# Attention heads: scores by 32-row products, then computed again transposed, with the maximum carried in spare rows

## The edit

Scores are made in full float32 from rows of one head alone: each head has its 16 rows of queries and keys at the start of a group of 32 partitions, and a product contracts over those 32. The three products for each expert become sixteen of 128x128, and the mask's four stay. The rows 16 to 19 of a group are 1 in the keys. When the maxima of a sequence are known, TensorE turns the table of negated maxima, and VectorE adds them to the queries, in row 16 + e for expert e. Four products of 32 rows by 512 columns then give the scores a second time, keys by queries, with the maximum already taken off. ScalarE's exponentials of those go straight to the place where the turned weights were copied, and GpSimd sets the masked ones to zero. The turning of the exponentials, the copies by VectorE, the high and low parts and the spreading of keys are gone. The lists of steps of each engine are put in another order, and the normalisation of the output comes one iteration later.

```diff
-        KZ = sb("KZ", [P, 2, 2 * BANK], F32R)
-        qs = sb("qs", [P, 2, NE * P], F32R)
+        KP = sb("KP", [P, 2, 2 * P])
+        qs = sb("qs", [P, 2, NE * P])
+        Qn = sb("Qn", [P, NE * P])
...
         def heads_pool(pool):
-            def spread_keys(b, par, n):
...
+            def causal(b, par, n, g):
+                pool.wait_ge(sem("exp2_done"), b * 4 + g - 3)
+                if n != 1 or g:
+                    pool.wait_ge(sem("causal_begun"), b * 4 + g - 4)
+                pool.tensor_tensor(own2[:, 0:1], own1[:, :], ones[:, :], ALU.mult).then_inc(sem("causal_begun"), 1)
+                part = PT[:, 1 - par, g, :].rearrange("p (e s) -> p e s", e=NE)
+                pool.affine_select(out=part, in_=part, compare_op=ALU.is_ge, fill=0.0, base=0,
+                                   pattern=[[0, NE], [1, P]], channel_multiplier=-1).then_inc(sem("causal_done"), 1)
...
+                if has(n, 1, NT + 1):
+                    for g in (0, 1):
+                        causal(b, par, n, g)
+                if par == 0 and has(n, 0, NT - 2):
+                    stage_sxT(p + 1)
+                if has(n, 1, NT + 1):
+                    for g in (2, 3):
+                        causal(b, par, n, g)
...
         def heads_pe(pe):
+            def scores_T(b, m, n, g):
+                par, z = m % 2, m // 2
+                if g >= 2:
+                    pe.wait_ge(sem("exp2_done"), b * 4 + g - 5)
+                pe.matmul(ps[:, 4 + g % 2, :], KP[rows_of_head(g), z if par else 1 - z, (1 - par) * P:(2 - par) * P],
+                          Qn[rows_of_head(g), :], start=True, stop=True).then_inc(sem("ST_done"), 1)
...
-                        for i in range(2):
-                            pe.matmul(ps[:, e, :], qs[:, par, e * P:(e + 1) * P],
-                                      KZ[:, par, i * BANK:(i + 1) * BANK], start=i == 0, stop=False)
-                        pe.matmul(ps[:, e, :], ident_bf[:, :], masked[:, :, :].rearrange("p n t -> p (n t)"),
-                                  start=False, stop=True).then_inc(sem("S_done"), 1)
...
+                if has(n, 1, NT + 1):
+                    pe.wait_ge(sem("max_done"), b * 4)
+                    if n is None or n >= 2:
+                        pe.wait_ge(sem("exp2_done"), b * 4 - 4)
+                    pe.transpose(ps[:, 5, 0:P], negmax[:, :], ident[:, :]).then_inc(sem("nm_T"), 1)
+                if has(n, 0):
+                    pe.wait_ge(sem("q_out"), b + 1)
+                    pe.wait_ge(sem("k_out"), p + 1)
+                    for e in range(NE):
+                        for g in range(NH):
+                            pe.matmul(ps[:, g, e * P:(e + 1) * P], qs[rows_of_head(g), par, e * P:(e + 1) * P],
+                                      KP[rows_of_head(g), z, par * P:(par + 1) * P], start=True, stop=False,
+                                      skip_group_check=True)
+                if has(n, 1, NT + 1):
+                    pe.wait_ge(sem("Qn_ready"), b)
+                    for g in (0, 1):
+                        scores_T(b, m, n, g)
+                if has(n, 0):
+                    for g in range(NH):
+                        pe.matmul(ps[:, g, :], ident_bf[:, :], masked[:, :, :].rearrange("p n t -> p (n t)"),
+                                  start=False, stop=True, skip_group_check=True).then_inc(sem("S_done"), 1)
+                if has(n, 0, NT - 1):
...
+                    project_q(b + 1, 1 - par)
+                if has(n, 2, NT + 2):
+                    pe.wait_ge(sem("causal_done"), b * 4 - 4)
...
+                    for g in range(NH):
+                        last = pe.matmul(ps[32 * g:32 * g + 32, 6, :], vs[:, (m // 2 + 1) % 2, par, g, :],
+                                         PT[:, par, g, :], start=True, stop=True)
+                    last.then_inc(sem("AV_done"), 1)
+                if has(n, 1, NT + 1):
+                    for g in (2, 3):
+                        scores_T(b, m, n, g)
+                if has(n, 3, NT + 3):
...
+                    for c in range(2):
+                        last = pe.transpose(ps[:, 7, c * P:(c + 1) * P], Ost[:, (m + 1) % 2, c * P:(c + 1) * P],
+                                            ident[:, :])
+                    last.then_inc(sem("OT_done"), 1)
+                if has(n, 2, NT + 2):
+                    pe.wait_ge(sem("AT_out"), b - 1)
+                    for g in range(NE):
+                        last = pe.transpose(ps[:, 6, g * P:(g + 1) * P], ATs[:, g * P:(g + 1) * P], ident[:, :])
+                    last.then_inc(sem("ATt_done"), 1)
+                if has(n, 3, NT + 3):
+                    pe.wait_ge(sem("OT_out"), b - 2)
+                    for c in range(2):
+                        last = pe.matmul(ps[:, 7, 256:256 + NH * NE], OTs[:, c * P:(c + 1) * P], wT_gate[c],
+                                         start=c == 0, stop=c == 1)
+                    last.then_inc(sem("gl_done"), 1)
+                if has(n, 0, NT - 2):
+                    if n is None or n >= 3:
+                        pe.wait_ge(sem("gl_out"), b - 2)
...
+                    if par == 1:
                         project_v(p + 1)
+                    else:
                         project_k(p + 1)
...
         def heads_act(act):
-                act.activation(kf, ps[:, 7, 0:2 * P], ACT.Copy)
-                act.activation(kh[:, :], ps[:, 7, 0:2 * P], ACT.Copy).then_inc(sem("k_out"), 1)
+                act.activation(KP[:, z, :], ps[:, 7, 0:2 * P], ACT.Identity, bias=own1[:, :]).then_inc(sem("k_out"), 1)
...
-                act.activation(qs[:, par, :], ps[:, 7, :], ACT.Copy, scale=float(D) ** 0.5)
-                act.activation(qf[:, par, :], ps[C:P, 7, :], ACT.Copy, scale=float(D) ** 0.5).then_inc(sem("q_out"), 1)
+                act.activation(qs[:, par, :], ps[:, 7, :], ACT.Copy, scale=float(D) ** 0.5).then_inc(sem("q_out"), 1)
...
+            def exponentials_T(b, par, n, g):
+                act.wait_ge(sem("ST_done"), b * 4 + g - 3)
+                if n is None or n >= 3:
+                    act.wait_ge(sem("AV_done"), b - 2)
+                act.activation(PT[:, 1 - par, g, :], ps[:, 4 + g % 2, :], ACT.Exp).then_inc(sem("exp2_done"), 1)
...
+                if has(n, 1, NT + 1):
+                    for g in (0, 1):
+                        exponentials_T(b, par, n, g)
+                if has(n, 0, NT - 1):
+                    q_out(b + 1, 1 - par)
...
+                if has(n, 2, NT + 2):
+                    act.wait_ge(sem("AV_done"), b - 1)
+                    act.activation(ATs[:, :], ps[:, 6, :], ACT.Copy).then_inc(sem("AT_out"), 1)
+                if has(n, 1, NT + 1):
+                    for g in (2, 3):
+                        exponentials_T(b, par, n, g)
+                if has(n, 3, NT + 3):
+                    act.wait_ge(sem("OT_done"), b - 2)
+                    act.activation(OTs[:, :], ps[:, 7, 0:2 * P], ACT.Copy).then_inc(sem("OT_out"), 1)
+                    act.wait_ge(sem("gl_done"), b - 2)
+                    act.activation(GL4[:, (m + 1) % 4, :], ps[:, 7, 256:256 + NH * NE], ACT.Copy).then_inc(sem("gl_out"), 1)
...
         def heads_dve(dve, ch):
-            def k_split(p):
...
-            def q_split(b, par):
...
+            def shifted_q(b, par):
+                dve.wait_ge(sem("nm_T"), b)
+                dve.wait_ge(sem("q_out"), b)
+                for e in range(NE):
+                    cs = slice(e * P, (e + 1) * P)
+                    last = dve.scalar_tensor_tensor(Qn[:, cs], ps[:, 5, 0:P], own_e[:, e:e + 1], qs[:, 1 - par, cs],
+                                                    ALU.mult, ALU.add)
+                last.then_inc(sem("Qn_ready"), 1)
...
-                        dve.tensor_copy(PT[:, (m + 1) % 2, e, :], ps[:, 4 + e % 2, :]).then_inc(sem("PT_out"), 1)
...
+                if has(n, 0):
+                    for g in range(NH):
+                        dve.wait_ge(sem("S_done"), b * 4 + g + 1)
+                        dve.tensor_reduce(negmax[:, 2 * D * g + D:2 * D * g + D + NE],
+                                          ps[:, g, :].rearrange("p (e t) -> p e t", t=P), AX.X,
+                                          ALU.max, negate=True).then_inc(sem("max_done"), 1)
```

More of the change, by code:

```diff
@@ L131, in tower @@
         masked = sb("masked", [P, NH, P], BF16)
-        own_rows = sb("own_rows", [P, 2 * NH])
-        own_head = sb("own_head", [P, NH])
+        own4 = sb("own4", [P, NH, NE])
+        own_e = sb("own_e", [P, NE])
+        own2 = sb("own2", [P, 2])
+        own1 = sb("own1", [P, 1])
+        negmax = sb("negmax", [P, P])
         WCOL = {"hl": 0, "wq0": 128, "wq1": 320, "wq2": 512, "wq3": 704, "wk": 896, "wv": 1088, "fc1": 1216,
@@ L156, in tower @@
         sxT = R1[:, 0:TP]
-        Pb = R1[:, 2048:4096].rearrange("p (e n) -> p e n", e=NE)
         PT = R1[:, 4096:8192].rearrange("p (z e n) -> p z e n", z=2, e=NE)
@@ L177, in tower @@
         fg = sb("fg", [P, NT * NH])
```

(147 more changed lines are left out.)

35 lines of the change are left out of this document (removed).

## The computation

```python
sx = jnp.einsum('bsh,ndh->bnsd', x, hl_w) + hl_b[None, :, None, :]
q = jnp.einsum('bnsd,neod->bneso', sx, wq)
k = jnp.einsum('bnsd,nod->bnso', sx, wk)
v = jnp.einsum('bnsd,nod->bnso', sx, wv)
causal = jnp.where(jnp.tril(jnp.ones((s, s), bool)), 0.0, -jnp.inf)
scores = jnp.einsum('bnesd,bntd->bnest', q, k) * d ** 0.5 + causal
att = jax.nn.softmax(scores, axis=-1)
qkv = jnp.einsum('bnest,bntd->bnesd', att, v)
...
gs = jax.nn.softmax(jnp.einsum('bnsf,nef->bnse', out, gate_w) + gate_b[None, :, None, :], axis=-1)
mixed = jnp.einsum('bnsed,bnse->bnsd', out.reshape(b, nh, s, ne, d), gs)
```

## Baseline

| | |
|---|---|
| time before, median of 3 runs | 923.75 us (922.81 to 928.53) |
| profiled execution, its own time / its span | 923.81 / 921.7 us |
| busy over the span: TensorE, VectorE, ScalarE, GpSimd | 701.5 (76%), 750.3 (81%), 554.5 (60%), 311.2 (34%) us |
| chain that ended last, share of the span | TensorE 55%, VectorE 26%, issue 7%, ScalarE 6%, GpSimd 4% |
| busy in each 20 us between 380 and 640 us: TensorE | 18.6 to 19.9 us |
| the same: VectorE / ScalarE / GpSimd | 18.4 to 19.3 / 14.9 to 17.6 / 5.1 to 13.3 us |
| granted TensorE clock between 380 and 640 us | 1.00 of full speed |

### One profiled run, no edit

The page is one execution under the profiler, slowest core; times in us unless marked ns, Lnnn a source line. Parts: engine busy times, 40 slices in busy tenths (PEclk is TensorE's granted clock), DMA queues, the critical chain, the costliest instruction groups (busy, mean ns, idle before and its releaser), DMA issues.

```text
span 921.7 us, 12141 instructions
## 1 busy us (share of the span) xinstructions
PE 701.5 (76%) x3726; PEld 410.2 (45%) x3757; DVE 750.3 (81%) x1188; ACT 554.5 (60%) x1260; POOL 311.2 (34%) x319
## 2 busy tenths in 40 slices
PE   0374989899999954999999999998284141296998
PEld 0332435344444442666766766765154121233443
DVE  0356798998899886799999999998766899966797
ACT  0273788798888833887887887886232295265100
POOL 7777872000000011236356356353106333330000
PEclk9997999999999987999999999999585575597999
DMA  2232220000000001000000000000000000000011
GB/s 21 23 21 20 19 19 2 1 1 1 1 1 0 0 5 42 1 2 1 0 0 0 0 1 0 0 1 1 0 1 0 0 0 0 1 0 1 1 23 23
DMA packets 18341, 5.37 MB, mean 6 GB/s; under 512 B 16352, under 2 KB 17280, under 8 KB 18304
## 3 DMA queue, kind: packets, MB, share of 16 engines
q0 software_dynamic: 3072, 2.50, 3.3%
q1 hardware_dynamic: 15232, 2.41, 1.5%
HBM read 3.84 MB, written 1.05 MB: 5 GB/s over the span
## 4 chain that ended last, share of the span: by engine, by line
PE 55%; DVE 26%; issue 7%; ACT 6%; POOL 4%; DMA 0%; DVEq 0%; ACTq 0%; POOLq 0%
PE ps L702 9%; PE ps L1542 5%; PE ps L694 5%; PE ps L695 5%; PE ps L974 5%; PE ps L953 4%; PE ps L929 3%; PE ps L994 3%; DVE R L631 3%; PE ps L1402 2%; ACT R L1086 2%; POOL R L2160 2%; PE ps L1397 2%; PE ps L955 1%; PE ps L1019 1%
## 5 line engine op out<-in xcount | busy, mean ns | idle before, releaser
L631 DVE TENSOR_TENSOR R<-R 128x1024 f16<-128x1024 f32 x128 | 156.2, 1225 | 29.2 <-ACT R L590 26.6
L1086 ACT ACTIVATE R<-ps,R 128x128 f32<-128x128 f32 x512 | 146.7, 381 | 13.5 <-PE ps L974 8.6
L702 PE MATMUL ps<-R,F 128*128 128x512 f16 x512 | 131.1, 379 | 6.4 <-DVE R L631 6.3
L590 ACT ACTIVATE R<-ps 128x1024 f32<-128x1024 f32 x128 | 129.9, 1022 | 1.7 <-PE ps L695 1.1
L694 PE MATMUL ps<-R 128*128 128x512 f16 x256 | 99.6, 389 | 7.1 <-ACT R L590 4.5
L695 PE MATMUL ps<-R 128*128 128x512 f16 x256 | 99.4, 388 | 0.0
L1170 DVE COPY R<-ps 128x512 f32<-128x512 f32 x128 | 87.6, 685 | 7.1 <-PE ps L974 6.2
L953 PE MATMUL ps<-KZ,qs 128*128 128x512 f32 x256 | 92.4, 443 | 0.2 <-DVE qs L1129 0.2
L1160 DVE TENSOR_REDUCE R<-ps 128x4 f32<-128x512 f32 x128 | 87.2, 682 | 5.4 <-PE ps L955 3.5
L974 PE MATMUL ps<-ident,R 128*128 128x128 f32 x512 | 77.6, 274 | 9.1 <-DVE R L1170 7.2
L589 ACT ACTIVATE R<-ps 128x1024 f16<-128x1024 f32 x64 | 65.5, 1023 | 28.7 <-PE ps L695 27.9
(11 more groups left out here) (355 smaller groups left out, 1495.1 us busy)
## 6 DMA issues: line engine op xcount, KB each, us to landing
out_dram<-h SPq DMA_DIRECT2D x3, 256.0 KB, 2.3
R<-L_tok_fourier_table_dram,idx POOLq DMA_INDIRECT x32, 3.3
R<-in_L_ffn_wq_dram SPq DMA_DIRECT2D x32, 1.0 KB
R<-n_L_tok_visit_table_dram,idx POOLq DMA_INDIRECT x32, 3.1
R<-in_L_tok_emb_table_dram,idx POOLq DMA_INDIRECT x32, 3.4
F<-in_L_ffn_Wd_dram SPq DMA_DIRECT2D x2, 256.0 KB
R<-in_L_ffn_fc_w_dram SPq DMA_DIRECT2D x16, 1.0 KB
cols<-in_L_ffn_fc_b_dram SPq DMA_DIRECT2D x16, 0.1 KB
```

What stands on the lines that cost most here:

```text
L590: act.activation(e32[:, u, :].rearrange("p (b n) -> p b n", b=2), s_in, ACT.Exp, scale=1.0 / FSCALE ** 2, accum_out=racc[:, bass.ds(j, 1), ...
L631: dve.tensor_tensor(el[:, u, :], e32[:, u, :], eh[:, u, :], ALU.subtract).then_inc(sem("e_split"), 1)
L702: pe.matmul(ps[:, ACC[k] + c, :], F4[:, bass.ds(j, 1), C:3 * C].rearrange("p t c -> p (t c)"), part[:, u, c * BANK:(c + 1) * BANK], start= ...
L1086: last = act.activation(Pb[:, e, g * P:(g + 1) * P], ps[:, e, g * P:(g + 1) * P], ACT.Exp, bias=negmax[:, e, g:g + 1])
```

## Expected

The prediction took the heads as the bound, paced by TensorE's order: a new chain of 9.1 us a sequence against 8.35 us, about +24 us in 32 sequences, with a slightly shorter start, gave 946 us, range 905 to 1015.

## Timing with the edit

Run time went up by 7.5%.

The changed kernel takes 993.02 us (median of 4 runs, 991.47 to 998.95) against 923.30 us: a ratio of 1.0752 (95% interval 1.0715 to 1.0789), slower by 70 us. These are lines of the profile's page of the kernel after; the third is the granted TensorE clock in 40 slices, in tenths of full speed, and behind it stand groups of instructions (busy us, mean ns of one, idle before and what ended it).

A forecast was written before the change was run, and what follows sets the result against it.

The forecast's parts named there:

- the direction: Whole kernel: slower by over 1% at chance 0.68, within 1% at 0.15, faster by over 1% at 0.17.
- the loop through the engines: In each sequence of the heads, a chain through four engines, each late step waiting for the one before: 9.1 us.
- The pace of before: Heads of the kernel before: 32 sequences starting from 368.1 to 635.3 us, so about 8.35 us each.
- The difference of 0.75 us a sequence: Heads: the new 9.1 us sequence against the old pace, about +24 us in 32 sequences.
- 32-row products side by side: Sixteen small scores fit beneath VectorE's 1.1 us steps if row groups run together; otherwise 2 to 3 us more a sequence.
- left with room: In the heads, VectorE loses copies and splits and has spare time, as GpSimd and ScalarE do; no size given.
- TensorE at full clock: Heads: step durations came from rows of the kernel before; the sum has no term for a lower clock.
- the way to the other side: Heads: late steps overlap better, the lighter TensorE list near 7.3 us sets the pace; about 893 us, faster chance 0.17.

## Afterwards

### Why the prediction was right in its direction and wrong in its size

**The main cause.** The forecast was 946 us, some 23 us slower than before; the measurement is 993 us, 70 us slower. The change replaces work that overlapped by a loop through TensorE, VectorE and ScalarE in every sequence. The order in which each engine's list runs puts waits into that loop, and with them TensorE's granted clock falls. An edit of order alone shows it: VectorE's copies of the turned tokens and its shift of the gate logits were put behind the shifted queries (the queries with the maxima added), and the gate chain (turned output, gate logits and their copies), which stood behind the last two exponentials, was moved ahead of them and in between. The kernel then took 937.2 us instead of 993.0 us: 56 us come back with the same instructions, and 10 us are left against the kernel before that ran beside it (927.3 us). The mean granted clock from 380 to 600 us rose from 0.90 to 0.99, so a part of the 56 us is the clock's. VectorE's edit alone gave 972.3 us, the gate chain's alone 961.3 us.

**What the forecast was short of.** It was 47 us short, and two terms stand at nothing in its sum: a late VectorE and a lower clock. With VectorE's steps put behind, 20.8 us came back; with the clock held at 1.00 by products that nobody reads, put into TensorE's waits, 18.2 us, after what these products cost. With both the kernel took 961.2 us, 31.8 us less, and the added products cost about 11 us (an estimate: some 0.35 us in each of 32 sequences). So the two terms come to about 43 of the 47 us.

**Right: the direction, and the loop through the engines.** The forecast counted the chain from the maxima to the next maxima, with two exponentials, a copy, the gate logits, another copy and a projection at its end, at 9.1 us a sequence. With VectorE's steps put behind, an iteration with a value projection takes 9.19 us where the clock does not fall. With a key projection, 8.95 us pass up to that projection at full clock (507.20 to 516.15 us in the changed kernel), and it and the turning behind it take another 0.66 us (540.63 to 541.29 us), where 0.35 us was forecast. That makes 9.4 us on average (estimated from these rows). The pace of before was also put too low, 8.35 us from the first and last score product, where four sequences in steady state take 34.6 us, 8.65 us each. The difference of 0.75 us a sequence, some 24 us in 32 sequences, came out as forecast; that it did so this closely is luck, since both paces were 0.3 us too low.

**Right: 32-row products side by side.** The sixteen small score products were forecast to fit beneath VectorE's shifted queries. They do: 32 records from 507.40 us take 1.17 us at full clock, and the shifted queries end at 508.64 us. Four records of the second scores (the scores made again, keys by queries) take 1.13 us, where two second scores were forecast at 0.9 and 1.06 us. Eight records of the query projection, with the same 128 columns over 128 rows, take 1.05 us, so four times the records cost hardly more. The Trainium skill, "TensorEngine Tiling (Array Packing)", section "Key Properties", says that different tiles can load weights and multiply in parallel. These records agree.

**Wrong: VectorE "left with room".** VectorE has room, 20.5 us busy in 44.3, but its list is in order, and the copies of the turned tokens were left ahead of the shifted queries. In every second sequence they wait for ScalarE's copy of the new keys, the last step of an iteration, and the second scores start 2.51 or 3.21 us after the turning of the maxima instead of 1.49 us: 1.0 and 1.7 us late in each group of four sequences. Putting the copies behind gave 20.8 us. The forecast looked for waits in TensorE's order alone, and did not follow the steps of VectorE's list across the end of an iteration.

**Wrong: TensorE at full clock.** Every duration of the sum was read at a granted clock of 1.00, as the heads had before. After the change the clock falls to half, 1.2 of 2.4 GHz, in every group of four sequences, and its mean over the 44.3 us of such a group is 0.88: sixteen small products take 2.07 us instead of 1.17, and the slowest of the four iterations takes 12.8 us at a mean clock of 0.73. TensorE now has gaps in every iteration, such as 1.13 us ahead of the second scores at 499.50 us and 0.64 and 0.35 us in the gate chain at 515.18 and 516.15 us, just before a fall. With products that nobody reads put into such gaps the clock stayed at 1.00 and the kernel took 974.8 us, 18 us less for more work. The products of 32 rows are the same there, so they alone do not bring the clock down. The Trainium skill, "TensorE: Matmul & The Clock Gate", Part 1, puts it as "the default state is throttled, and activity releases the throttle". The run with the added products agrees.

**Wrong: the way to the other side.** A pace of 7.3 us by a lighter TensorE list was named, for 893 us. With both edits of order TensorE is busy 207 of 220 us at a clock of 0.99, and a sequence still takes 8.9 us. Its list is no lighter than it was: about 8.4 us busy a sequence, against 8.3 us before (estimated from 207 and 212 busy us of 220 and from the two paces). Four pairs of score products (two products for each expert) and sixteen turns go, but sixteen small products, four second scores, a turning and more changes of array form come.

**What stays open.** The terms are not cleanly apart: VectorE's edit gives 20.8 us alone and 13.6 us beside the added products. Which gap brings the clock down was not separated: its mean from 380 to 600 us stayed at 0.90 with VectorE's edit alone, was 0.95 with the gate chain's alone and 0.99 with both. Of the 10 us that are left with both edits of order, 4.8 us in 240 us are waits of the key projection for tokens that GpSimd copies late; the rest was not separated.

### What to carry to other kernels

Where a change puts a new round trip between engines into a software pipeline, write down for one iteration what each engine's list has ahead of every step of that round trip, the tail of the iteration before included; a step on an engine with room can still be late, by 20.8 us in all here. Take durations at the granted clock that the new schedule will leave, not at that of the old one: here gaps on TensorE were paid twice, as waits and as a lower clock. And an engine's freed time is worth nothing while the chain that sets the pace does not run through its work: VectorE was busy 90.6 us less here, and the kernel was slower.

### What the runs showed of the hardware that was not expected

TensorE's granted clock fell to half again and again, at nearly the same places of each group of four sequences, though the longest wait recorded for TensorE between 400 and 680 us is 1.8 us. With two 512-column products in one wait and four turns in another, which change nothing in the lists of the other engines, it stayed at 1.00 from 380 to 640 us; with a better order of the steps and no added product it was 0.99 from 380 to 600 us.

A change between products of different array forms keeps the next product back by about 0.09 us. In the changed kernel the turning of the maxima (128 rows) starts 0.11 us after another turning of the same form (496.88 and 496.99 us), but the first small score product (32 rows) starts 0.20 us after the turning of the maxima (507.20 and 507.40 us), at full clock both times. There are five such changes a sequence, two in the kernel before. The Trainium skill, "TensorEngine Tiling (Array Packing)", section "Key Properties", says that changing the tiling mode drains TensorE. The trace agrees, at this small cost.
